# Block maxima of the FFN's hidden values kept as 11 groups of 8 with gaps, in a tile apart from their inverses

## What was changed

The maxima go to a new tile, `ham`, of 11 rows of 9 values, of which the first 8 of each are used; the inverses keep the place in `hsc` that the two shared before. `fh_max` reads its 1408 values as 11 x 8 x 16 and writes 11 x 8. `fh_scale` reads these 11 rows of 8, 9 values apart, and writes the same 88 adjoining values as before. As the maxima are no longer where GpSimd reads the inverses, `fh_max` of job n now waits for the scale of job n - 2, and `fh_inverse` for GpSimd's last read of the inverses of n - 2. The constants of the schedule are written with a `GAP`, which equals NB, so the ticks stay the same. One wait of ScalarE, in `keep_hq`, for the last transposes of the attention's probabilities, goes.

```diff
@@ schedule
-ATT_AT, FFN2_AT, TICKS = FFN_AT + NB, FFN_AT + 2 * NB, FFN_AT + 3 * NB + 18
+GAP = NB
+ATT_AT, FFN2_AT, TICKS = FFN_AT + NB, FFN_AT + NB + GAP, FFN_AT + 2 * NB + GAP + 18
@@ tiles
-        hsc = ring("hsc", 2, [128, 2, 88])
+        hsc, ham = ring("hsc", 2, [128, 2, 88]), ring("ham", 2, [128, 11, 9])
@@ vector()
             def block_max(am, values):
-                return e.tensor_reduce(am, blocks(values), AX, ALU.max, apply_absolute_value=True)
+                return e.tensor_reduce(am, values, AX, ALU.max, apply_absolute_value=True)
@@ fh_max
-                    w.wait_ge(fh_y[1], n - 1)
-                    block_max(hsc[n % 2][:, 0, :], hh[n % 3]).then_inc(fh_am, 1)
+                    w.wait_ge(fh_s, n - 1)
+                    block_max(ham[n % 2][:, :, 0:8], hh[n % 3].rearrange("p (a k b) -> p a k b", a=11, b=16)).then_inc(fh_am, 1)
@@ fh_scale
-                    block_scale(hsc[n % 2][:, 1, :], hsc[n % 2][:, 0, :]).then_inc(fh_s, 1)
+                    block_scale(hsc[n % 2][:, 1, :].rearrange("p (a k) -> p a k", a=11), ham[n % 2][:, :, 0:8]).then_inc(fh_s, 1)
@@ fh_inverse
+                    w.wait_ge(fh_y[1], n - 1)
                     w.wait_ge(fh_s, n + 1)
                     e.reciprocal(hsc[n % 2][:, 0, :], hsc[n % 2][:, 1, :]).then_inc(fh_ri, 1)
@@ keep_hq
-                    w.wait_ge(p_turned, NT * NB if n >= NB else 0)
```

More of the change, by code:

```diff
@@ L211, in att_job @@
         def att_job(t):
-            return t - ATT_AT if ATT_AT <= t < FFN2_AT else None
+            return t - ATT_AT if ATT_AT <= t < ATT_AT + NB else None
         def vector():
@@ L256, in weights_scales @@
                     am, s = [wsc[:, k, :] for k in range(2)]
-                    block_max(am, qw).then_inc(q_steps, 1)
+                    block_max(am, blocks(qw)).then_inc(q_steps, 1)
                     w.wait_ge(q_steps, 1)
@@ L422, in fx_max @@
                     w.wait_ge(fx_y, n - 1)
-                    block_max(xsc[n % 2][:, 0, :], fz[n % 3]).then_inc(fx_am, 1)
+                    block_max(xsc[n % 2][:, 0, :], blocks(fz[n % 3])).then_inc(fx_am, 1)
             def fx_scale(n):
```

## What the kernel has to compute

```python
def fp4_quant_dequant(x):            # BLOCK = 16
    xb = x.reshape(shape[:-1] + (shape[-1] // BLOCK, BLOCK))
    scale = jnp.max(jnp.abs(xb), axis=-1, keepdims=True) / 6.0
    scale = jnp.maximum(scale, jnp.float32(1e-12))
    xn = xb / scale
    idx = jnp.searchsorted(_MID, jnp.abs(xn))
    q = _GRID[idx] * jnp.sign(xn) * scale
    return q.reshape(shape)

def _L0_ffn_ref(x, w_gate, w_up, w_down):
    gate = fp4_linear(x, w_gate)     # both operands through fp4_quant_dequant
    y = fp4_linear(x, w_up)
    h = jax.nn.silu(gate) * y
    return fp4_linear(h, w_down)

x = x + rwkv_layers(_layernorm(x))   # 4 layers
x = x + _L0_ffn_ref(_layernorm(x), ...)
x = x + attention(_layernorm(x), ...)
x = x + _L0_ffn_ref(_layernorm(x), ...)
```

## The kernel as it stood

| | before |
|---|---|
| median of 3 runs | 1414.1 us (1412.24 to 1419.84) |
| the profiled execution, and its span | 1414.5 us, 1413.1 us |
| PE busy | 1305.1 us (92%) |
| DVE busy | 1280.8 us (91%) |
| ACT busy | 1253.0 us (89%) |
| POOL busy | 1179.1 us (83%) |
| chain that ended last | PE 63%, DVE 24%, issue 7%, ACT 3%, POOL 2% |

### Its profile

One profiled execution on the slowest core, in us unless ns is written; L12 is line 12 of the kernel. 1 busy time (PEld: TensorE's weight loads), 2 busy tenths in 40 slices (PEclk: granted clock), 3 DMA queues, 4 the chain that ended last, 5 costly groups with the idle time before them and its releaser, 6 DMA issues.

```text
span 1413.1 us, 23624 instructions
## 1 busy us (share of the span) xinstructions
PE 1305.1 (92%) x7245; PEld 931.7 (66%) x7245; DVE 1280.8 (91%) x2185; ACT 1253.0 (89%) x2525; POOL 1179.1 (83%) x1227
## 2 busy tenths in 40 slices
PE   2568899999999999999999999989999999889996
PEld 1235567767666766666666776767677888666775
DVE  6999999999999999999999999569999666699995
ACT  6789999999999999999999998977777888967864
POOL 6999999999999999999998999879988534478874
PEclk9879999999999999999999999999999999999999
DMA  7000000001000000000000000010000000001001
GB/s 230 0 1 1 1 2 1 1 2 32 1 2 1 1 1 1 1 1 1 1 1 1 1 1 16 24 31 22 17 1 1 1 1 1 1 8 31 23 29 33
DMA packets 26924, 18.55 MB, mean 13 GB/s; under 512 B 1072, under 2 KB 26160, under 8 KB 26800
## 3 DMA queue, kind: packets, MB, share of 16 engines
q1 hardware_dynamic: 26800, 17.05, 4.1%
HBM read 12.85 MB, written 4.19 MB: 12 GB/s over the span
## 4 chain that ended last, share of the span: by engine, by line
PE 63%; DVE 24%; issue 7%; ACT 3%; POOL 2%; DMA 0%; DVEq 0%; SPq 0%; ACTq 0%; POOLq 0%
PE ps L1129 14%; PE ps L1112 13%; PE ps L1029 4%; PE ps L1119 4%; PE ps L1099 3%; PE ps L1082 3%; PE ps L1068 3%; PE ps L1075 3%; PE ps L1076 3%; DVE hsc L248 3%; PE ps L1238 2%; PE ps L1167 2%; PE ps L1220 2%; DVE W L455 2%; DVE W L485 2%
## 5 line engine op out<-in xcount | busy, mean ns | idle before, releaser
L1112 PE MATMUL ps<-xk,W 128*128 128x512 f32 x512 | 266.3, 603 | 1.4 <-DVE W L455 1.4
L1129 PEld LDWEIGHTS ps<-W,kf 128*128 128x128 f32 x2048 | 244.9, 192 | 31.2 <-issue 30.1
L1129 PE MATMUL ps<-W,kf 128*128 128x128 f32 x2048 | 250.4, 276 | 0.0
L748 ACT ACTIVATE z<-X,ln_rs 128x128 f32<-128x128 f32 x512 | 233.0, 667 | 4.3 <-POOL ln_rs L597 4.3
L855 ACT ACTIVATE kf<-ps 128x512 f32<-128x512 f32 x256 | 195.9, 765 | 3.1 <-PE ps L1112 3.1
L1029 PE MATMUL ps<-idn,z 128*128 128x128 f32 x664 | 106.1, 285 | 61.4 <-DVE aa L358 39.5
L1029 PEld LDWEIGHTS ps<-idn,z 128*128 128x128 f32 x664 | 83.3, 147 | 119.2 <-issue 61.2
L862 ACT ACTIVATE kf<-kf 128x1024 f32<-128x1024 f32 x128 | 158.1, 1235 | 0.0
L1112 PEld LDWEIGHTS ps<-xk,W 128*128 128x128 f32 x512 | 88.0, 194 | 58.6 <-issue 56.6
L704 POOL TENSOR_TENSOR W<-W,hsc 128x704 f32<-128x704 f32 x64 | 88.7, 1386 | 45.1 <-DVE W L485 45.1
L595 POOL TENSOR_TENSOR ln_rs<-ln_rs,mhalf 128x8 f32<-128x8 f32 (+1 forms) x70 | 124.5, 1779 | 0.0
(11 more groups left out here) (168 smaller groups left out, 3986.9 us busy)
## 6 DMA issues: line engine op xcount, KB each, us to landing
X<-x_in SPq DMA_DIRECT2D x16, 256.0 KB, 6.9
xi<-x_in SPq DMA_DIRECT2D x16, 256.0 KB, 2.9
out<-X SPq DMA_DIRECT2D x16, 256.0 KB, 2.3
W<-weights SPq DMA_DIRECT2D x4, 832.0 KB, 8.4
W<-fp4w SPq DMA_DIRECT2D x1, 560.0 KB, 3.7
row<-rows SPq DMA_DIRECT2D x1, 192.0 KB, 3.0
wqkv<-qkv SPq DMA_DIRECT2D x1, 96.0 KB, 5.9
idn<-ident SPq DMA_DIRECT2D x1, 64.0 KB, 2.8
```

Of the source, the lines that this page charges most:

```text
L748: last = e.activation(chunk(dst, j), chunk(src, j), ACT.Identity, bias=rs[:, 1, j:j + 1], scale=rs[:, 0, j:j + 1])
L1112: e.matmul((pF0, pF1)[f % 2][:, :], w_of(r, WCK + f), xk[r % 2][:, :], start=True, stop=True).then_inc(kf_mm[f], 1)
L1129: last = e.matmul(chunk(pKV, j), kf[r % 3][:, f, j * 128:(j + 1) * 128], w_of(r, WCV + f), start=f == 0 and j == 0, stop=f == 3, skip_grou ...
```

## Timing with the edit

About level: a run takes 0.22% less time than it did.

| | before | after |
|---|---|---|
| median | 1415.7 us, 20 runs (1412.07 to 1419.84) | 1413.18 us, 20 runs (1410.3 to 1414.35) |
| ratio of the times | | 0.9978, 95% interval 0.9969 to 0.9988 |
| profiled execution, its span | 1414.5 us, 1413.1 us | 1414.35 us, 1412.9 us |
| VectorE busy | 1280.8 us | 1274.7 us |

The kernel became faster by 0.22% (0.12 to 0.31%), which is 3.1 us of 1415.7; the medians are 2.5 us apart. The two profiled executions hide it: their spans are alike, because the one of after reached its first `fh_max` 2.93 us later (939.49 against 936.56 us), in layer steps that the change does not touch. So the times between the jobs are compared here.

The account below looks back on a forecast made before the run. The prediction took VectorE to set the pace where the change acts, GpSimd close behind at first. About 12 to 15 jobs paying in full save 4 to 5 us: 1414.1 - 4.6 = 1409.5 us, range 1404.5 to 1415.5.

Parts of the forecast that it names:

- VectorE sets the pace where the change acts, with GpSimd close behind it in the first stretch: 980 to 1080 us: VectorE busy 49.98 and 49.85 of 50, GpSimd first 48.79; 1310 to 1350: 39.13 of 40, GpSimd 35.27.
- jobs before 1030 us would win little: Early FFN jobs: little gain expected, since GpSimd has only 1.2 of 50 us to spare there.
- The scale waits for GpSimd, and 11 rows against 88 values free it: Scale of 88 values: held until GpSimd's multiply ends, median 537 ns; 11 rows read should put it on one unshared path.
- Its own time without a hold, about 240 ns: Scale of 88 values, unheld at half pace: 190 ns plus some 50 for the slower stream, about 240 ns.
- the feared way to a slower kernel: Maximum's rows of 8 cost 0.2 us each, or another short VectorE instruction collides with GpSimd: 1416 us; slower by over 0.5%: 0.07.
- The sum, a saving of 4.6 us: Whole kernel: 1414.1 - 4.6 = 1409.5 us, from jobs paying in full, put at 4 to 5 us.
- 12 to 15 jobs "in full": FFN jobs whose tick gains the whole 0.3 us of a median scale: about 12 to 15, together 4 to 5 us.
- The bound of 9.5 us: Most that the 32 scales could save, at 0.3 us for a median scale: 9.5 us.
- The forecast time, 1409.5 us: Whole kernel after the change: 1409.5 us, with chance 0.66 for within 0.5% and 0.27 for faster by over 0.5%.
- 1414 us, the time if nothing moved: Case in which the scale stays shared with GpSimd: nothing moves, 1414 us; no separate chance given.
- `fh_sub` releases GpSimd earlier by as much: `fh_sub`, which releases GpSimd's next multiply after an idle 0.94 us, comes earlier by as much as the scale saves.

## Review

### Why the prediction was right on the mechanism and somewhat too large in the size

The main cause first. Before, VectorE's scale of 88 values was held until GpSimd's running multiply ended. The changed one, which reads 11 rows and writes 88 values, is not held: its median went from 537 to 233 ns and its total from 13.8 to 7.5 us. In the ticks where VectorE sets the pace this shortened the tick from 10.26 to 9.95 and 10.10 us in turn. From the fourth FFN job to the last, the starts of the jobs drew together by 3.03 us. The whole time fell by 2.5 us between the medians (1415.7 and 1413.18 us), or by 3.1 us by the ratio of the times, 0.9978.

- **VectorE sets the pace where the change acts, with GpSimd close behind it in the first stretch: right for the later stretch, half right for the first.** It was busy 39.13 of 40 us from 1310 to 1350 us, and the tick fell there when it got less work. From 980 to 1030 us it was busy 49.98 of 50 us, but that counted the time in which the scale was held. There each scale got 0.45 us shorter, VectorE's busy time fell to 48.25 us, and the tick stayed at 10.50 us, with GpSimd busy 48.79 of 50. With 0.8 us less GpSimd work a tick, the same ticks fell to 10.25 us without the change and to 9.95 to 10.09 us with it. That jobs before 1030 us would win little was forecast, and they won 0.01 us.
- **The scale waits for GpSimd, and 11 rows against 88 values free it: right, and shown by runs.** In the kernel before, all 18 scales that took more than 250 ns end 50 to 70 ns behind a GpSimd multiply that had started before them. With the maxima in a tile of their own but adjoining, the median was 538 ns and the ticks were those of before. With 8 rows and gaps it was 538 ns, again ending 60 ns behind GpSimd's multiply. With 11 rows 12 apart in place of 9 it was 234 ns, with 8 rows 13 apart 542 ns. The gaps, their width, the tile and the waits drop out as causes; what is left is 11 rows of 8 against 8 rows of 11. (No run parted the count of rows from their length, so that an odd count is what matters is argued and not shown by runs.) The Trainium skill, "Vector Engine (DVE) Microarchitecture Reference", section 5.1, has the float32 two-port mode need an outer dimension that is even, or odd and equal in source and destination. By that rule, 8 or 88 rows against 88 are in it and 11 against 88 are not, and all five layouts agree. "SBUF — State Buffer", section "SBUF: two separate sides" of the Trainium skill, calls the port pair that such an instruction shares with GpSimd an exclusive lock held for the whole instruction. The end 60 ns behind GpSimd's fits it.
- **Its own time without a hold, about 240 ns: right.** It took 233 ns, against 187 to 190 for the quickest form with adjoining or 8 rows, so the layout with 11 rows costs some 43 ns. Where no GpSimd multiply was in the way, as in the last jobs, the change loses that: 0.06 us over the last four.
- **The maximum costs no more for its rows of 8 (the feared way to a slower kernel): right.** 1619 ns in the mean, before and after. Nor did the other short scale, of 32 values, collide with GpSimd more than before: 9.4 us in all, both times.
- **The sum, a saving of 4.6 us: too large.** It took 0.3 us for 12 to 15 jobs "in full". That makes 3.6 to 4.5 us, and not the 4 to 5 that it went on with. The count was about right, as two groups of ticks did pay, 13 in all; the saving per tick was not. They paid 1.14 us from the tenth job's start to the sixteenth's and 1.86 us from the twenty-first's to the twenty-eighth's, which is 0.23 us a tick and not 0.3. In these stretches the scales gave up 1.82 and 2.33 us, so 1.15 us of their gain was not passed on. Every second tick of the second group got 0.16 us shorter and not 0.31: in these, VectorE starts its multiply in `mul_up` 0.15 us later behind the instruction ahead of it than in the others. At 1347.93 us, and in the first stretch, the same instruction waits 0.20 us for ScalarE, so this is probably the same wait; no run isolated it. Near the attention's start one tick came out 0.23 us longer, for a reason that stays open. The bound of 9.5 us was wrong too: it multiplied the saving of a median scale by 32, where the busy time of the line, 13.8 us before and 7.5 after, gives 6.3 us.
- **The forecast time, 1409.5 us against 1413.2 measured.** It began at 1414.1 us, the median of three runs, where twenty gave 1415.7: 1.6 us of the miss of 3.7 lie there, and 2.1 us in the saving (4.6 against 2.5 between the medians). The stated range of 1404.5 to 1415.5 us also held 1414 us, the time if nothing moved, so that the measured time lies in it says little for the mechanism. That is shown by the ticks.
- **`fh_sub` releases GpSimd earlier by as much: right.** In the tick at 1324 us, GpSimd's idle time before its second multiply fell from 0.94 to 0.63 us, by the 0.31 us of the scale. In the first stretch, where GpSimd was busy 48.79 of 50 us before and after, nothing was won by it.

What stays open is how closely the whole time follows the ticks. The times of before reach 1419.8 us and those of after only 1414.4 us, and the kernels with adjoining maxima and with 8 rows had one or two runs above 1419 as well. Without the seven of its twenty runs above 1418 us, the mean of before is 1.7 us above that of after, so the closeness of 3.1 us by the ratio to 3.03 us by the job starts is in part chance. The profiled executions do not include such a long run, so whether the shorter scale also keeps these away isn't shown. The medians of the two kernels with the scale still held were 1.5 and 2.2 us under that of before beside them, with intervals that reach 1.0004 and 0.9999, where their traces show no saving in the FFN's full ticks. And the first `fh_max` started at 934.9 to 939.0 us in the five traces with a held scale and at 937.2 to 939.5 us in the three with a free one; with one trace of each kernel, whether that offset is chance is not shown. So the effect in the FFN is 3.0 us, and that on the whole time is known only as 0.12 to 0.31%, 1.7 to 4.4 us.

### What to carry to other kernels

A tiny VectorE instruction whose durations spread widely (190 to 1008 ns for 88 values), and whose long runs all end some 60 ns behind a GpSimd instruction in the timeline, is probably held by GpSimd, and the profile counts the hold as busy. Try a layout like the one here, 11 rows read against 88 values written: it cost some 43 ns and saved the hold (0.3 us in the median). 8 rows with gaps did not. Take the bound of the gain from the busy total of the group, not from the median times the count, and count only ticks in which that engine alone is full: where GpSimd had 48.79 of 50 us the saved 0.45 us a tick gave nothing. To judge a change of 0.2%, compare the times between the starts of the same instruction in both traces, and not the spans. In the full stretches they repeated within 0.02 us here; elsewhere single ticks differed by 0.6 to 1.4 us between kernels whose scale was the same, so compare tick by tick before adding up.

### What the runs showed of the hardware

A float32 `tensor_scalar` of 88 values from SBUF to SBUF takes 187 to 190 ns at best with adjoining values or with 8 rows of 11, and 226 to 245 ns with 11 rows of 8; only the second is free of GpSimd. The maximum of 1408 values, which also reads and writes SBUF, keeps 1605 to 1621 ns in all 32 jobs of the kernel before, and neither the third dimension nor the gaps in what it writes change its mean of 1619 ns.
